# Two reorderings of ScalarE's program in the local-attention stage of a twelve-stage decoder kernel

## The diff under test

On ScalarE, `shift(r)` goes from behind `exps(q, 1)` to ahead of it, and `norms(p)` goes from behind `value(p, 0)` to ahead of it. No instruction is added, removed or resized, and the other engines' programs stay.

```diff
--- before.py
+++ after.py
@@ -3024,10 +3024,11 @@
             if z is not None:
                 gelu(z, 2)
                 a.preload_act_table_set(LOGS)
+            if r is not None:
+                shift(r)
+
             if q is not None:
                 exps(q, 1)
-            if r is not None:
-                shift(r)
             if p is not None:
                 square(p, 2)
             if q is not None:
@@ -3040,8 +3041,8 @@
             if r is not None:
                 roots(r)
             if p is not None:
+                norms(p)
                 value(p, 0)
-                norms(p)
             if q is not None:
                 out(q, 1)
             if p is not None:
```

## The computation

```python
def shift_token(t):
    t1, t2 = jnp.split(t, 2, axis=-1)
    t2 = jnp.pad(t2, ((0, 0), (1, 0), (0, 0)))[:, :-1]
    return jnp.concatenate([t1, t2], axis=-1)

def _layer(x, wqkv, qs, ksc, wo, lg, lb, w1, b1, w2, b2):
    b, n, _ = x.shape
    h = shift_token(x)
    qkv = h @ wqkv
    q, k, v = jnp.split(qkv, 3, axis=-1)
    to_heads = lambda t: t.reshape(b, n, HEADS, DIM_HEAD).transpose(0, 2, 1, 3)
    q, k, v = (to_heads(q), to_heads(k), to_heads(v))
    q = l2norm(q) * qs
    k = l2norm(k) * ksc
    q, k = rotary_xpos(q, k)
    o = local_attention(q, k, v)
    o = o.transpose(0, 2, 1, 3).reshape(b, n, INNER)
    x = x + o @ wo
    h = shift_token(x)
    mu = h.mean(-1, keepdims=True)
    var = h.var(-1, keepdims=True)
    h = (h - mu) / jnp.sqrt(var + 1e-05) * lg + lb
    h = h @ w1 + b1
    a, g = jnp.split(h, 2, axis=-1)
    h = a * jax.nn.gelu(g, approximate=False)
    x = x + h @ w2 + b2
    return x
...
x = _layernorm(x + _L0_ffn_ref(x, ...), axis=-1)
```

## The kernel as it stood

| | |
|---|---|
| time, median of 3 | 1356.03 us |
| lowest and highest | 1355.81 us, 1360.4 us |
| the profiled execution's own time | 1360.4 us |
| its span in the profile | 1358.6 us |
| mean granted TensorE clock | 0.945 of full speed |

### Its profile

How to read it: one execution, slowest core, us unless ns; L and a number is a source line. 1 busy time by engine, 2 the same in 40 slices (tenths; PEclk the granted TensorE clock), 3 DMA queues, 4 the chain that set the end, 5 groups by cost and what they waited for, 6 DMA issues and landing times.

```text
span 1358.6 us, 24114 instructions
## 1 busy us (share of the span) xinstructions
PE 1161.4 (85%) x8725; PEld 778.9 (57%) x8725; DVE 888.2 (65%) x2470; ACT 664.3 (49%) x1934; POOL 470.4 (35%) x411
## 2 busy tenths in 40 slices
PE   6999896898998688876898767986999999996995
PEld 4666683556666453322555544554846667764794
DVE  2666668787776489997675586763566567675234
ACT  4666452566666465552364302653533456663221
POOL 0333202644443057773510005206610034443432
PEclk9999998999999798887899878998999989998998
DMA  9100000000000034441000020003710000001693
GB/s 396 77 1 1 2 1 0 1 2 1 1 1 2 24 94 125 125 124 31 2 2 0 1 87 1 2 1 102 222 35 2 2 1 1 1 1 42 225 301 99
DMA packets 32246, 72.79 MB, mean 54 GB/s; under 512 B 4135, under 2 KB 16172, under 8 KB 31552
## 3 DMA queue, kind: packets, MB, share of 16 engines
q1 hardware_dynamic: 29664, 66.97, 15.3%
q0 software_dynamic: 2464, 4.27, 0.9%
HBM read 66.31 MB, written 8.81 MB: 55 GB/s over the span
## 4 chain that ended last, share of the span: by engine, by line
PE 58%; DVE 22%; issue 6%; ACT 5%; POOL 5%; DMA 3%; SPq 0%; DVEq 0%; POOLq 0%; ACTq 0%
PE PS L699 7%; PE PS L334 4%; PE PS L367 4%; DVE PS L2549 4%; PE PS L765 3%; PE PS L347 3%; PE PS L1270 3%; PE PS L376 2%; PE PS L316 2%; DVE arena L2556 2%; PE PS L1286 2%; PE PS L85 2%; PE PS L1650 2%; PE PS L314 2%; PE PS L689 1%
## 5 line engine op out<-in xcount | busy, mean ns | idle before, releaser
L566 POOL TENSOR_TENSOR arena<-arena,small 128x768 f32<-128x768 f32 (+1 forms) x64 | 107.8, 1684 | 178.8 <-DVE small L508 107.7
L923 DVE TENSOR_REDUCE arena<-PS 128x2 f32<-128x512 f32 (+1 forms) x192 | 108.8, 609 | 59.0 <-PE PS L693 57.9
L857 ACT ACTIVATE arena<-PS 128x512 f32<-128x512 f32 (+1 forms) x192 | 92.3, 532 | 110.3 <-PE PS L699 110.3
L441 ACT ACTIVATE arena<-arena,small 128x256 f32<-128x256 f32 (+1 forms) x256 | 119.3, 470 | 0.5 <-DVE small L498 0.5
L498 DVE CUSTOM_DVE_ANT_0 arena<-PS,arena 128x256 f32<-128x256 f32 (+1 forms) x256 | 84.8, 387 | 49.1 <-PE PS L334 49.1
L2356 PE MATMUL PS<-arena,w_consts 128*128 128x512 f32 x128 | 84.5, 749 | 33.2 <-DVE arena L2556 32.0
L699 PE MATMUL PS<-arena 32*128 32x256 f32 (+1 forms) x768 | 99.9, 377 | 13.8 <-DVE arena L923 8.7
L693 PE MATMUL PS<-arena 32*128 32x256 f32 (+1 forms) x768 | 97.0, 378 | 2.8 <-DVE arena L923 1.6
L2600 POOL TENSOR_TENSOR arena<-arena 128x512 f32<-128x512 f32 x64 | 80.3, 1271 | 37.1 <-DVE PS L2549 28.1
L699 PEld LDWEIGHTS PS<-arena 32*128 32x128 f32 x768 | 65.2, 189 | 43.5 <-ACT arena L857 31.3
L2549 DVE TENSOR_TENSOR_SCAN PS<-PS,arena 128x512 f32<-128x512 f32 x64 | 78.7, 1230 | 9.4 <-POOL arena L2600 1.9
(11 more groups left out here) (465 smaller groups left out, 2898.5 us busy)
## 6 DMA issues: line engine op xcount, KB each, us to landing
w_last<-in_L3fw SPq DMA_DIRECT2D x22, 768.0 KB, 5.0
arena<-rows SPq DMA_DIRECT2D x32, 512.0 KB, 4.7
w_last<-in_L2fw SPq DMA_DIRECT2D x23, 312.0 KB, 3.5
w_last<-in_first SPq DMA_DIRECT2D x1, 4917.5 KB, 22.5
w_rest<-in_rest SPq DMA_DIRECT2D x1, 3904.0 KB, 31.6
w_last<-in_last SPq DMA_DIRECT2D x1, 2884.0 KB, 9.8
w_last<-in_first SPq DMA_DIRECT2D x1, 2176.0 KB, 10.6
L2f_sorted<-in_empty SPq DMA_DIRECT2D x1, 1518.0 KB, 24.9
```

Of the source, the lines that this page charges most:

```text
L441: ins = a.activation(p, p, ACT.Exp, bias=self.nm[:, i % 3, r, t:t + 1], scale=-1.0, accum_out=self.ss[:, i % 3, r, t:t + 1])
L566: g.tensor_tensor(p, p, ri, ALU.mult).then_inc(self.pn_done.sem, 1)
L857: a.activation(self.PT[:, q % 8, :], PS[:, 3 + q % 3, 0:2 * n], ACT.Exp).then_inc(self.e_done.sem, 1)
L923: v.tensor_reduce(dst, src, AX.X, ALU.max, negate=True).then_inc(self.mx_done.sem, 1)
```

## Timing with the edit

The kernel now needs 0.78% more time.

The kernel after the change takes 1366.3 us (median of 4, 1365.35 to 1368.21) against 1356.38 us for the kernel before beside it (median of 4): 9.9 us more, a ratio of 1.0078 with a 95% interval of 1.0059 to 1.0096. It is slower, clear of the noise, by less than 1%. A ratio here comes with its interval and is not the quotient of the two medians beside it, which is 1.0073 for this pair.

A forecast was written before the change was run, and what follows sets the result against it. It took the chain through VectorE's reciprocal as the bound, with nothing later absorbing the delay. Six turns at 1.7 us plus 0.8 for turn 8 gave 11.0 us, from 1356.0 to 1367.0 us, range 1362.5 to 1370.0.

The forecast's parts named there:

- The forecast mechanism: First half of the change: shift(r), put first, waits for TensorE's transposes and delays ready exps(q, 1) by 1.7 us.
- The two parts of the delay: Before exps(q, 1) on ScalarE: 0.92 us idle waiting for transposes and two copies of about 0.39, together 1.7 us.
- The term that was too large: shift(r)'s two copies on ScalarE ahead of exps(q, 1), counted at about 0.39 us each.
- the chain that ended last: Runs through VectorE's reciprocal after the exponentials, rotations behind it; nothing later was expected to absorb the 1.7 us delay.
- The prediction's rival: TensorE sets the turn's length, its slack absorbs the delay, H2 comes 0.6 us sooner: about 1352 us; chance of faster 0.03.
- The second half: norms(p) ahead of value(p, 0) on ScalarE: worth about nothing, since VectorE scales q while TensorE catches up.

## Looking back

### Why the prediction was right

**Outcome.** The forecast was 1367.0 us, 11.0 more than before; measured were 1366.3, 9.9 more (ratio 1.0078, 1.0059 to 1.0096). The forecast mechanism is the one that the runs show.

**The main cause.** ScalarE runs its program in order, and the stage runs in turns that all engines share. The shift's two copies read transposes that TensorE makes only after a projection, 0.9 us later than the maxima that the exponentials wait for. With the shift put first, ready exponentials stand behind work that is not ready, so they start 1.6 us later in each full turn, and VectorE, whose reciprocal of their sums stands ahead of the rotations, idles 1.57 us. Moving the shift alone lengthened the turn from 27.94 to 29.51 us and the kernel from 1357.86 to 1366.64 us (medians); both halves together gave a turn of 29.52 us. Six full turns (turns 2 to 7) make 9.5 us of it, and turn 8 another 0.75 (from the norms of turn 7 to the exponentials of turn 8 pass 19.85 instead of 19.10 us), together 10.2 us; the stage as a whole took 10.1 us more, the kernel 9.9.

**The two parts of the delay.** The prediction split it into 0.92 us of waiting and 0.78 of copies. The trace after has 385.75 - 384.82 = 0.93 of waiting (384.82 is when the exponentials would have started) and 386.42 - 385.75 = 0.67 of copies. The split was tested: with TensorE's transposes put ahead of its projection, and ScalarE's new order kept, the turn fell to 28.66 us, 0.72 above before. There the waiting is down to 0.07 us (the copies start at 352.17, the exponentials could have at 352.10), so what remains is about the 0.67 of the copies.

**The term that was too large.** The prediction counted the copies as twice 0.39, but the second one overlaps the exponential behind it by 0.10 us (it runs from 386.14 for 0.38, the exponential starts at 386.42). That makes 1.6 instead of 1.7 us a turn, 0.6 us over six turns. The Trainium skill states such an overlap, "Back-to-back ACTIVATEs overlap by ≈ 93 ns" (ScalarE: Activation LUTs, section What ACT_TABLE_LOAD costs); the 0.10 us here agree. The two copies themselves do not overlap: the first starts at 385.75 and takes 0.38, the second starts at 386.14. So the trace bears the overlap out for one of these two pairs.

**Who passes the delay on.** The prediction said that VectorE passes it on, since its reciprocal lay on the chain that ended last and its rotations stood behind it. When VectorE's rotation was put ahead of the reciprocal in the changed kernel, the exponentials were as late as ever, and yet the turn fell to 28.24 us and the time to 1.0014 (1.0004 to 1.0024) of before. The same edit without the moved shift shortened six turns by only 1.1 us, where after the change it shortened them by 7.7. In this order of VectorE's program the moved shift costs 28.24 - 27.82 = 0.42 us a turn, and VectorE still idles 0.31 of it; so the late exponentials cost mostly what VectorE idles. The prediction's rival was that TensorE sets the turn, absorbs the delay, and that the shift's output, ready sooner, wins something. The output was ready 0.6 us sooner (2.42 instead of 3.03 us after the start of the maxima), and yet the turn grew by 1.58 of the 1.60 us of delay: nothing was absorbed or won. TensorE is the busiest engine in this stretch, 25.7 of 28 us before the change against VectorE's 21.5. The row has the stretch and its length, the busy us and instructions of TensorE, its weight loads, VectorE, ScalarE and GpSimd, then granted clock, DMA share and GB/s:

```profile
290.00:318.00 28.00, 25.69 (x229) 17.71 (x228) 21.54 (x51) 18.70 (x60) 12.86 (x12) 1.00 0.00 1
```

The change that cost 1.6 us a turn touched neither TensorE's work nor its order. The Trainium skill advises "Optimize this engine first" of the engine with the highest occupancy, and for TensorE to judge headroom by its share of peak arithmetic or by the busy share of its weight loads (Perfetto Trace Analysis, section Identifying the Most-Contended Engine). By the weight loads, 17.7 of 28 us, TensorE stands behind VectorE's 21.5, which agrees with what the runs show.

**The second half.** The prediction gave it nothing. With the norms alone ahead of the value copy the turn was 27.93 us and the ratio 1.0008 (0.9996 to 1.0020), though TensorE then waited 5.9 us in all for the copy in the six turns. The timeline shows VectorE scaling q meanwhile, and its next maxima came with no idle time ahead of them; the wait did not reach them.

### What to carry to other kernels

When two ready times are known, order an in-order engine's work by them: an instruction that waits holds up ready work behind it, and the price is the wait plus its own duration, less what overlaps. Whether that price reaches the end is read on the next engine: look for what stands behind the instruction that takes the late result, and if independent work can go ahead of it, the delay is mostly filled (1.6 us a turn became 0.3). A new wait on a busier engine (TensorE, 0.84 us a turn) can cost nothing when another engine's work covers it.

### What the runs showed of the hardware

The granted TensorE clock at the head of this stage differs from execution to execution: in 215 to 240 us the seven traces have from 0.73 to 1.00 of full speed. Columns of the rows: stretch, its length, busy us and instructions of TensorE, its weight loads, VectorE, ScalarE and GpSimd, then granted clock, DMA share and GB/s. First the kernel before:

```profile
215.00:240.00 25.00, 17.87 (x72) 7.75 (x74) 19.31 (x64) 9.39 (x24) 8.33 (x7) 0.86 0.00 1
```

Then the kernel with the shift alone moved:

```profile
215.00:240.00 25.00, 19.05 (x61) 8.53 (x64) 18.08 (x59) 8.73 (x21) 8.02 (x6) 0.73 0.00 1
```

Both traces have 0.50, the 1.2 GHz level, in 217 to 220 us, after TensorE had been busy for 2.3 and 2.0 of the six us from 211 to 217. By 223 the first is back at 1.00, the 2.4 GHz level; the second stays at 0.50 to 226 and falls below 1.00 once more in 232 to 238 (mean 0.72).

At 0.73 instead of 0.86 the way from the norms of turn 0 to those of turn 1 took 22.0 us instead of 21.1, in turns in which no moved copy stands ahead of exponentials. That 0.9 us is a tenth of the effect under study, and is why the readings here go by turns 2 to 7, behind that stretch, and by the medians, not by one span.
